# Scaling and splitting the last chunk of the attention outputs on VectorE and ScalarE, in PSUM, instead of on GpSimd, in SBUF

## What was changed

VectorE multiplies the outputs of the last chunk by their inverses in place in the PSUM bank, ScalarE makes `hi` from the bank (`late_high`), and VectorE subtracts to make `lo` (`late`). GpSimd and the copy to SBUF have no part in the last chunk any more. The waits of `value` and `output` follow: a PSUM bank of the last chunk is free for `s` + 2 once its `lo` is made.

```diff
@@ -881,7 +881,8 @@
         unit_ready, p_ready = m.sem("unit_ready"), m.sem("hp_ready")
         pv_ready, o_copied, l_copied, o_split = m.sem("hpv_ready"), m.sem("ho_copied"), m.sem("hl_copied"), m.sem("o_split")
         sums_in, inv_ready, spread_in = [m.sem(f"sums_in{i}") for i in range(2)], m.sem("inv_ready"), m.sem("spread_in")
-        late_inv, inv_out, inv_rows = m.sem("late_inv"), m.sem("inv_out"), nc.dram_tensor("inv_rows", (P, P), F32).ap()
+        late_scaled, late_hi, late_split = m.sem("late_scaled"), m.sem("late_hi"), m.sem("late_split")
+        inv_out, inv_rows = m.sem("inv_out"), nc.dram_tensor("inv_rows", (P, P), F32).ap()
         eps_set, scale3_ready = m.sem("eps_set"), m.sem("scale3_ready")
 
         out_ready, x2_ready, var3_ready, std3_ready, xn3_ready = (m.sem(n) for n in (
@@ -1017,17 +1018,6 @@
                     pool.tensor_tensor(oTlo[:, c, side(b)], oT[:, c, side(b)], oThi[:, c, side(b)].bitcast(F32),
                                        ALU.subtract).then_inc(o_split, 1)
 
-                def normalise_pair(s):
-                    pair, b = divmod(s, B)
-                    c, at = pair // 2, slice(2 * (pair % 2) * DK, (2 * (pair % 2) + 2) * DK)
-                    pool.wait_ge(o_split, 2 * (DC - 1) + s - LAST)
-                    pool.wait_ge(o_copied, s + 1)
-                    pool.wait_ge(late_inv, s - LAST + 1)
-                    link(pool.tensor_tensor(oT[at, c, side(b)], oT[at, c, side(b)], hb[at, s % 2], ALU.mult))
-                    link(pool.tensor_copy(oThi[at, c, side(b)], oT[at, c, side(b)]))
-                    pool.tensor_tensor(oTlo[at, c, side(b)], oT[at, c, side(b)], oThi[at, c, side(b)].bitcast(F32),
-                                       ALU.subtract).then_inc(o_split, 1)
-
                 max_rows(0)
                 for k in range(1, NH):
                     max_rows(k)
@@ -1037,9 +1027,7 @@
                         normalise((k - 10) // 4, (k - 10) % 4)
                 normalise(2, 0)
                 normalise(2, 1)
-                for s in range(LAST, NS):
-                    normalise_pair(s)
-                pool.wait_ge(o_split, 2 * (DC - 1) + NS - LAST)
+                pool.wait_ge(o_split, 2 * (DC - 1))
 
                 with pool.Fori(1, E // 2 + 1) as r:
                     for j in range(2):
@@ -1160,11 +1148,11 @@
                             pe.wait_ge(val_copied, NT)
                             pe.wait_ge(qk_lo, NG)
                         pe.wait_ge(p_ready, (2 * pair + 1) * NU + (b + 1) * 3)
-                        if s >= 2:
-                            pe.wait_ge(o_copied, s - 1)
+                        if 2 <= s:
+                            pe.wait_ge(o_copied, min(s - 1, LAST))
                             pe.wait_ge(l_copied, min(s - 1, LAST))
                         if s >= LAST + 2:
-                            pe.wait_ge(late_inv, s - 1 - LAST)
+                            pe.wait_ge(late_split, s - 1 - LAST)
                     v0, l0 = 2 * (pair % 2), 2 - 2 * (pair % 2)
                     for kt in tiles:
                         wide, at = S - kt * P, COLUMN[kt]
@@ -1242,7 +1230,10 @@
                     if t >= EARLY:
                         pe.wait_ge(x2_ready, t - EARLY + 1)
                     for d in chunks:
-                        pe.wait_ge(o_split, B * d + t // QT + (3 if d == DC - 1 else 1))
+                        if d == DC - 1:
+                            pe.wait_ge(late_split, t // QT + 3)
+                        else:
+                            pe.wait_ge(o_split, B * d + t // QT + 1)
                         for k, (a, b) in enumerate(halves):
                             ins = pe.matmul(ps[:, OUT[t]], o[a][:, d, tile(t)], wo[b][:, d], start=d == 0 and k == 0,
                                             stop=d == DC - 1 and k == 2)
@@ -1296,8 +1287,7 @@
                         output(t, (DC - 1,))
                 pe.wait_ge(sim_split, 2)
                 output(6, range(DC))
-                pe.wait_ge(o_copied, NS)
-                pe.wait_ge(late_inv, NS - LAST)
+                pe.wait_ge(late_split, NS - LAST)
                 turn(0)
                 output(7, range(DC))
                 turn(1)
@@ -1382,9 +1372,13 @@
                     act.wait_ge(pv_ready, s + 1)
                     if s == 0:
                         act.wait_ge(wo_split, 1)
-                    if pair // 2 == SPREAD_IN[0]:
-                        act.wait_ge(o_split, B)
                     act.copy(oT[v0:v0 + 2 * DK, pair // 2, side(b)], ps[v0:v0 + 2 * DK, PV + s % 2]).then_inc(o_copied, 1)
+
+                def late_high(s):
+                    pair, b = divmod(s, B)
+                    at = slice(2 * (pair % 2) * DK, (2 * (pair % 2) + 2) * DK)
+                    act.wait_ge(late_scaled, s - LAST + 1)
+                    act.copy(oThi[at, DC - 1, side(b)], ps[at, PV + s % 2]).then_inc(late_hi, 1)
 
                 def sums(s):
                     pair = s // B
@@ -1440,14 +1434,17 @@
                         probs(k, u)
                         if u == 1 and k + 1 < NH:
                             max_high(k + 1)
-                        if u == 2 and k >= 2:
+                        if u == 2 and 2 <= k < LAST + 2:
                             outputs(k - 2)
+                        if u == 0 and k - 3 >= LAST:
+                            late_high(k - 3)
                         if u == 3 and 2 <= k < LAST + 2:
                             sums(k - 2)
                     if k == NH:
                         act.activation(primed[:, 0:1], varp[:, NT - 1:NT], ACT.Sqrt).then_inc(colsq_copied, 1)
                     if k >= NH:
-                        outputs(k - 2)
+                        late_high(k - 3)
+                late_high(NS - 1)
                 act.wait_ge(colsq_ready, 1)
                 act.copy(colsq[:], ps[:, COLSQ, 0:E]).then_inc(colsq_copied, 1)
                 act.wait_ge(eps_set, 1)
@@ -1556,16 +1553,21 @@
                         row_max(h, t)
                         if t == 2 and h in (8, 12):
                             invert((h - 8) // 4)
-                def invert_pair(s):
-                    pair = s // B
+                def late(s):
+                    pair, b = divmod(s, B)
                     v0, l0 = 2 * (pair % 2) * DK, (2 - 2 * (pair % 2)) * DK
+                    at = slice(v0, v0 + 2 * DK)
                     dve.wait_ge(pv_ready, s + 1)
-                    dve.reciprocal(hb[v0:v0 + 2 * DK, s % 2], ps[l0:l0 + 2 * DK, PV + s % 2]).then_inc(late_inv, 1)
+                    link(dve.reciprocal(hb[at, s % 2], ps[l0:l0 + 2 * DK, PV + s % 2]))
+                    dve.tensor_tensor(ps[at, PV + s % 2], ps[at, PV + s % 2], hb[at, s % 2], ALU.mult).then_inc(late_scaled, 1)
+                    dve.wait_ge(late_hi, s - LAST + 1)
+                    dve.tensor_tensor(oTlo[at, DC - 1, side(b)], ps[at, PV + s % 2], oThi[at, DC - 1, side(b)].bitcast(F32),
+                                      ALU.subtract).then_inc(late_split, 1)
 
                 max_low(NH - 1)
                 invert(2)
                 for s in range(LAST, NS):
-                    invert_pair(s)
+                    late(s)
 
                 def add_out(t):
                     dve.wait_ge(out_ready, t + 1)
```

## What the kernel has to compute

```python
x = x + cross_attention(layernorm(x), ctx)          # 8192 keys, mask
# 16 heads of 32, causal, latent projections
c_q, c_kv = ln(x) @ W_dq, ln(x) @ W_dkv
Q, K, V = c_q @ W_uq, c_kv @ W_uk, c_kv @ W_uv      # reshaped to heads
attn = softmax(where(causal, Q K^T / sqrt(32), -inf))
x = x + (attn @ V).reshape(B, S, 512) @ W_o
# 16 experts, gated: q, k, v by expert, attention, expert output
xn = x / norm(x); logits = xn @ sn - sigmoid(gates)
w = softmax(where(mask > 0, gated, -inf))
q, k, v = (sum_e w[:, e] * (x @ p[e]) for p in (q_proj, k_proj, v_proj))
x = x + sum_e w[:, e] * (attention(q, k, v) @ o_proj[e])   # x in the third: layernorm(x)
```

## Baseline

| | |
|---|---|
| time before, median of 3 runs | 901.78 us (899.08 to 902.01) |
| profiled execution, its own time | 901.04 us |
| its span in the profile | 899.2 us |
| TensorE (matmul) busy | 854.2 us, 95% |
| VectorE busy | 458.3 us, 51% |
| GpSimd busy | 299.5 us, 33% |
| ScalarE busy | 241.7 us, 27% |
| GpSimd on the last chunk (lines 1026, 1027, 1028) | 5.1 + 2.4 + 5.1 us, 468.6 to 482.1 us of the span |

### Its profile

One profiled execution on the slowest core, in us unless ns is written; L12 is line 12 of the kernel. 1 busy time (PEld: TensorE's weight loads), 2 busy tenths in 40 slices (PEclk: granted clock), 3 DMA queues, 4 the chain that ended last, 5 costly groups with the idle time before them and its releaser, 6 DMA issues. The chain is left out here.

```text
span 899.2 us, 13393 instructions
## 1 busy us (share of the span) xinstructions
PE 854.2 (95%) x4707; PEld 713.5 (79%) x4707; DVE 458.3 (51%) x995; ACT 241.7 (27%) x516; POOL 299.5 (33%) x258
## 2 busy tenths in 40 slices
PE   6888999999998998999998999999999999899997
PEld 5667888888886765565556899999999999777885
DVE  5945444444444848676562662233222333267777
ACT  4332323232322275565531700000000000133221
POOL 0009722333203021234377333533533533012333
PEclk9999999999999999999998989999999999999999
DMA  8233211111100115656332103122121110000001
GB/s 336 97 106 106 59 59 48 58 47 58 47 0 3 47 28 125 131 114 138 86 89 57 56 1 94 47 76 64 47 90 50 47 58 0 1 1 10 14 24 48
DMA packets 49179, 57.73 MB, mean 64 GB/s; under 512 B 4776, under 2 KB 33392, under 8 KB 48624
## 3 DMA queue, kind: packets, MB, share of 16 engines
q1 hardware_dynamic: 47344, 56.99, 21.7%
q0 software_dynamic: 1792, 0.19, 0.2%
HBM read 42.25 MB, written 2.15 MB: 49 GB/s over the span
## 5 line engine op out<-in xcount | busy, mean ns | idle before, releaser
L1644 DVE SCALAR_TENSOR_TENSOR acc<-ps,w,acc 128x384 f32<-128x384 f32 x120 | 74.2, 619 | 173.4 <-PE ps L1278 173.4
L1278 PE MATMUL ps<-expert_hi,head_qkT 128*128 128x384 f32 x512 | 132.4, 339 | 0.0
L1278 PE MATMUL ps<-Wv_hi,head_qkT 128*128 128x384 f32 x512 | 130.4, 336 | 0.0
L1278 PEld LDWEIGHTS ps<-expert_hi,head_qkT 128*128 128x128 f32 x512 | 93.8, 191 | 0.0
L1278 PEld LDWEIGHTS ps<-Wv_hi,head_qkT 128*128 128x128 f32 x512 | 92.6, 188 | 0.0
L1278 PE MATMUL ps<-expert_lo,head_qkT 128*128 128x384 f32 x256 | 86.5, 338 | 0.0
L1278 PE MATMUL ps<-Wv_lo,head_qkT 128*128 128x384 f32 x256 | 86.0, 336 | 0.0
L1861 DVE SCALAR_TENSOR_TENSOR x<-ps,w,x 128x512 f32<-128x512 f32 x96 | 68.3, 750 | 19.6 <-PE ps L1766 19.6
L1519 DVE CUSTOM_DVE_ANT_0 ps<-ps,tri 128x128 f32<-128x128 f32 (+3 forms) x128 | 62.6, 504 | 29.5 <-PE ps L1131 29.4
L1776 ACT COPY qkT<-ps 128x512 f32<-128x512 f32 x4 | 2.2, 596 | 253.7 <-PE ps L1717 253.7
L539 ACT ACTIVATE probs<-probs,shift 128x512 f32<-128x512 f32 x32 | 23.3, 727 | 142.9 <-DVE shift L728 142.9
(11 more groups left out here) (312 smaller groups left out, 1897.6 us busy)
## 6 DMA issues: line engine op xcount, KB each, us to landing
qk<-head_qkT SPq DMA_DIRECT2D x48, 256.0 KB, 4.4
ctx_raw<-in_ctx_dram SPq DMA_DIRECT2D x10, 1024.0 KB, 5.3
expert_raw<-in_qp_dram SPq DMA_DIRECT2D x16, 256.0 KB, 3.2
expert_raw<-in_kp_dram SPq DMA_DIRECT2D x16, 256.0 KB, 3.8
expert_raw<-in_vp_dram SPq DMA_DIRECT2D x16, 256.0 KB, 4.1
expert_out_raw<-in_op_dram SPq DMA_DIRECT2D x16, 256.0 KB, 2.6
x<-in_x_dram SPq DMA_DIRECT2D x2, 1024.0 KB, 11.1
mask_rows_a<-in_mask_dram SPq DMA_DIRECT2D x2, 1024.0 KB, 13.7
```

Of the source, the lines that this page charges most:

```text
L1278: ins = pe.matmul(ps[:, YBANK[t], 0:Q3], a[:, d, tile(t)], b[j][:, d], start=i == 0, stop=i == 3 * DC - 1)
L1644: dve.scalar_tensor_tensor(out=y[:, t], in0=ps[:, YBANK[t], 0:Q3], scalar=w[:, t, bass.ds(r * 2 + (j - 2), 1)], in1=y[:, t], op0=ALU.mult, ...
```

## On the chip

Faster: a run takes 0.51% less time than it did.

The changed kernel takes 896.39 us (median of 20 runs, 894.09 to 901.55) against 901.12 us (20 runs, 899.08 to 903.76) before: a ratio of 0.9949, 95% interval 0.9938 to 0.9960, or 4.7 us faster. I had forecast 2.6 us, so the gain is 1.8 times that; the median lies 0.1 us under the lower end of my range (896.5).

What follows compares the result with a forecast made beforehand. The prediction took TensorE to bound the kernel: 7.0 us of old wait and low clock removed, less 2.2 us of new wait and 2.2 us of its clock, gains 2.6 us, giving 899.2 us, range 896.5 to 901.6.

Steps and rivals of the forecast that it cites:

- TensorE bounds the kernel and stands still once at the change: Before chunk 3 of the projection, TensorE, which bounds the kernel, waits 4.03 us for GpSimd's third low part.
- The clock of the projection behind it: After the old wait, the clock is granted at 0.52 and 0.63 over 7.27 busy us, losing about 3.0 us.
- the third and fourth low parts: Last chunk: chains end near 465.1, 470.8 and 476.4; chunk 3's matmuls come after 474, so both parts are in time.
- VectorE's chain for one pair: Last chunk: reciprocal 3.34 us, product and difference about 0.69 each, ScalarE's copy 0.58, three handovers of 0.1; 5.6 us.
- a wait of 2.2 us ahead of the last value matmuls: Last value matmuls need the bank of pair-and-half 13, free at 465.1 instead of about 462.8; TensorE stops about 2.2 us.
- this wait lowers the clock too: Behind the new wait at the last value matmuls, lost clock costs 2.2 us, taken between 1.8 and 3.0 us.
- the old order costs 4.03 us of wait: Ahead of chunk 3: 4.03 us wait, with lost clock about 7.0 us, all on the path; the change removes all the wait.
- My sum of 2.6: Whole kernel: 7.0 us of old order less 2.2 of new wait less 2.2 of its clock, 2.6 us gained.
- ScalarE's wait in the last head: In the last head's turn ScalarE waits about 2 us, hidden because TensorE has value matmuls to do meanwhile.
- GpSimd's head start on the expert weights: GpSimd is free earlier for the first expert's weights, which nobody waits for; no gain claimed.
- The strongest way to slower: Last head: ScalarE's wait delays exponentials, TensorE stops twice, each stop lowers the clock; 903.5 us; slower overall given 0.09.

## Afterwards

### Why the direction was right and the size was not

The main cause of the measured 4.7 us: before, TensorE stood still for 4.0 us in one trace and 5.5 us in another until GpSimd had made the third low part of the last chunk, and then ran at a granted clock of 0.50 to 0.63 for some 6 us, which cost 3.0 and 2.8 us more (13.98 and 13.81 us for matmuls that take 10.99 at full clock). After, that part is ready 7.9 us early, and the stop is replaced by a smaller one, 2.15 us of wait and 1.65 us of low clock. I had forecast a gain of 2.6 us. Three runs carry this. With the old stop filled by other matmuls, and all work left on GpSimd, the kernel took 896.07 us, as fast as the changed one (895.94 us). The changed kernel with its new stop taken away, by a free PSUM bank for the last value matmuls, took 892.35 us. With a wait of 5.53 us put back at the old place the changed kernel took 905.75 us, slower than the kernel before (901.36 us beside it).

Point by point:

- That TensorE bounds the kernel and stands still once at the change, for GpSimd: right. The clock of the projection behind it: 3.0 us forecast, 2.99 and 2.82 us in the two traces of the kernel before, 2.64 us when the wait was put back. The Trainium skill, "TensorE: Matmul & The Clock Gate", section "What's actually happening", says that the clock has these two levels and that the activity of the array releases the higher one; the traces agree, with 0.50 and 0.79 granted behind the wait and 1.00 once the matmuls had run back to back.
- That the third and fourth low parts, made on VectorE and ScalarE, come in time: right. VectorE's chain for one pair was put at 5.6 us and took 5.4 to 5.5.
- That the change adds a wait of 2.2 us ahead of the last value matmuls, whose PSUM bank comes free later: right, 2.15 us.
- That this wait lowers the clock too, at a cost of 2.2 us: the clock was low, the size was not right. From the start of the last value matmuls to the projection it is 4.85 us after and 3.20 us in the second trace of before (463.42 to 466.62), so the low clock cost 1.65 us. With this wait gone the stretch from the last head's first unit to the next stage shrank by 3.67 us, near 2.15 + 1.65; the time fell by 3.6 us by the medians, by only 2.1 us by the ratios of six runs each. I had taken a size between those of two other stops and not looked at what ran behind this one.
- That the old order costs 4.03 us of wait: this is the larger miss. I read the wait from one trace, in which a low clock between 453 and 458 us (0.66 granted) had made TensorE 1.60 us late. When the clock was full there, the wait was 5.45 us and its end stayed where GpSimd put it: 38.36 and 38.71 us from the last head's first unit to the next stage. The wait was the slack of a chain that GpSimd led, so the time that TensorE had lost ahead of it was free. The changed kernel, whose clock was full there in all its traces, has no such wait to lose it in.
- The sum with the measured terms: from the last head's first unit to chunk 3 it is 22.64 us after, and 19.10 us up to the old wait in the second trace of before, so the new wait and its clock cost 3.54 us net. (One by one they make 3.80; 0.10 us of it was idle time at that place before too, and 0.16 us is the overlap of neighbouring matmuls.) Then 5.45 + 2.82 - 3.54 = 4.73 us; the stretch itself shrank by 4.7 to 5.1 us and the time by 4.7 us. My sum of 2.6 is short by 1.4 us of old wait, and had 0.9 us too much for the new wait and its clock; the old low clock was 0.2 us smaller than put.
- That ScalarE's wait in the last head is hidden and GpSimd's head start on the expert weights is worth nothing: the first holds (1.26 us, where I had put 2, and TensorE waits for no exponentials). The second agrees with the run that left all work on GpSimd and gained as much, but was not tried by itself.
- The strongest way to slower, two stops of TensorE by late exponentials, did not happen.

### What to carry to other kernels

Price a wait by the chain that ends it and not by its length in one trace: where the releaser's chain is fixed, the wait is what is left over, and anything that the waiting engine does faster ahead of it makes it longer. Compare the distance between two events outside the wait, before and after. A stop of TensorE costs its length and the low clock behind it, and it can be removed without making the slow engine faster: here putting 4.1 us of ready matmuls ahead of the waiting ones was worth as much as moving the work to two other engines. The Trainium skill, "Perfetto Trace Analysis", section "Optimization Strategies", advises to speed up the engine that TensorE waits for; the run with only the order changed (896.07 us) shows that filling the wait is another way.

### What the runs showed of the hardware that was not expected

- The clock behind a short stop varied between traces of one kernel. After a wait of 1.4 us for the last row of maxima the next 5 us had 0.66 in one trace of the kernel before and 1.00 in the other; it was low as well (0.80) in the trace with the old stop filled, and full in the five traces of the changed kernel and its variants. The Trainium skill, "TensorE: Matmul & The Clock Gate", section "What's actually happening", says that the number of slow matmuls at the start of one kernel varies between its runs; these traces show the like behind a short stop. Whether the split between the two kernels is chance stays open. Behind the wait of 2.15 us the clock was low every time (0.66 from 463 to 468 in all four traces that have it).
- An instruction on half of the partitions is no cheaper: GpSimd took 1.28 us for 64 x 512 and for 128 x 512, VectorE 0.69 us for both. Each of the late pairs fills 64 partitions, so the last chunk cost GpSimd twice what the others did per number.
- VectorE's reciprocal of 64 x 512 took 3.36 us against 0.69 us for a product of the same size, most of the 5.4 us chain.
